# Attention train of a decoder layer: scores three steps behind the query products and the turn five, in place of four and six

### What does this kernel compute?

```python
hq = (q @ Wq).reshape(Bq, Lq, D_K, N_HEADS)
attn = jnp.einsum('bidn,bjdn->bijn', hq, hk)
idx = Lq - 1 - jnp.arange(Lq)[:, None] + jnp.arange(Lk)[None, :]
b_full = jnp.einsum('bidn,jdn->bijn', hq, head_r)
attn = attn + jnp.take_along_axis(b_full, idx[None, :, :, None], axis=2)
...
attn = jax.nn.softmax(attn, axis=2)
out = jnp.einsum('bijn,bjdn->bidn', attn, hv)
hw = jax.nn.sigmoid(q @ head_w)
out = out * hw[:, :, None, :]
```

### What was edited?

Unit m's scores are taken in step m+3 and its turn and values in step m+5. The distance between the two stays two steps. The constants below follow from the two numbers: the train has 21 steps in place of 22, VectorE evicts the first five query products in place of the first six, the second banks for position products serve three steps in place of four, and the normalisation and routing stay where they were as counted from the end of the train. The rings (seven of queries, four of position products, three of fetched positions) keep their sizes.

```diff
         NP = NU // 2
-        SCORES, VALUES = 4, 6
+        SCORES, VALUES = 3, 5
         STEPS = NP + VALUES
         HALF = PAIRS - 1 + VALUES
```

### What did one profiled run look like?

How to read it: one execution, slowest core, us unless ns; L and a number is a source line. 1 busy time by engine, 2 the same in 40 slices (tenths; PEclk the granted TensorE clock), 3 DMA queues, 4 the chain that set the end, 5 groups by cost and what they waited for, 6 DMA issues and landing times.

```text
span 316.7 us, 7206 instructions
## 1 busy us (share of the span) xinstructions
PE 280.4 (89%) x2516; PEld 193.1 (61%) x2516; DVE 214.3 (68%) x866; ACT 176.8 (56%) x519; POOL 188.7 (60%) x207
## 2 busy tenths in 40 slices
PE   2985949899999849879999999986989999999997
PEld 0874415864456724457777777876866437944496
DVE  5479999999999475575566566985783476524311
ACT  3269624478555404389989898986572535123300
POOL 3129897996983032379788778898640199128600
PEclk9999788999999978999999999996899999999999
DMA  7920000000000353877466645574200760085001
GB/s 220 288 70 1 1 1 0 4 0 0 1 0 3 81 151 119 242 235 231 143 192 180 198 145 182 170 201 96 63 0 2 205 161 0 7 239 159 0 2 33
DMA packets 28261, 31.88 MB, mean 101 GB/s; under 512 B 5632, under 2 KB 20416, under 8 KB 28224
## 3 DMA queue, kind: packets, MB, share of 16 engines
q1 hardware_dynamic: 27936, 31.34, 33.9%
q10 hardware_dynamic: 288, 0.07, 0.1%
HBM read 20.94 MB, written 10.45 MB: 99 GB/s over the span
## 4 chain that ended last, share of the span: by engine, by line
PE 56%; DVE 27%; ACT 9%; POOL 3%; issue 3%; DMA 1%; DVEq 0%; POOLq 0%
PE ps L1646 8%; PE ps L1595 6%; PE ps L1629 6%; PE ps L1631 6%; PE ps L1543 5%; DVE ps L1085 5%; PE ps L1407 5%; DVE ps L1088 5%; PE ps L1522 5%; DVE ps L1077 4%; ACT region L876 4%; PE ps L1583 4%; DVE region L1094 4%; PE ps L1563 4%; PE ps L1469 2%
## 5 line engine op out<-in xcount | busy, mean ns | idle before, releaser
L876 ACT ACTIVATE region<-region,nmax 128x120 f32<-128x120 f32 x128 | 48.8, 385 | 6.6 <-DVE nmax L1185 6.6
L641 POOL TENSOR_TENSOR region<-region,maskadd 128x480 f32<-128x480 f32 x32 | 42.0, 1333 | 13.6 <-DMA region<-rel_rows 13.6
L1595 PE MATMUL ps<-hvo,region 120*128 120x128 f32 x256 | 34.8, 286 | 5.7 <-DVE region L1208 3.7
L1595 PEld LDWEIGHTS ps<-hvo,region 120*128 120x128 f32 x256 | 31.6, 196 | 8.4 <-DVE region L1208 4.9
L676 POOL TENSOR_TENSOR region<-region,hvo 128x512 f32<-128x512 f32 x22 | 27.4, 1269 | 15.4 <-DMA hvo<-pw_rows 13.1
L1306 DVE TENSOR_TENSOR region<-hk,ps 128x512 f32<-128x512 f32 x28 | 19.2, 685 | 24.8 <-ACT hk L888 24.8
L888 ACT ACTIVATE hk<-ps 128x512 f32<-128x512 f32 x28 | 16.7, 595 | 32.9 <-PE ps L1631 32.8
L656 POOL TENSOR_TENSOR region<-region,rden 128x480 f32<-128x480 f32 x32 | 32.0, 1000 | 2.5
L1085 DVE TENSOR_REDUCE ps<-ps 128x8 f32<-128x96 f32 x128 | 33.1, 259 | 0.0
L1088 DVE TENSOR_TENSOR ps<-region,ps 128x80 f32<-128x80 f32 x128 | 30.7, 240 | 0.4 <-POOL region L564 0.3
L1077 DVE TENSOR_TENSOR ps<-region,ps 128x80 f32<-128x80 f32 x128 | 30.2, 236 | 0.0
(11 more groups left out here) (171 smaller groups left out, 546.9 us busy)
## 6 DMA issues: line engine op xcount, KB each, us to landing
rel_rows<-region SPq DMA_DIRECT2D x32, 302.0 KB, 3.1
region<-rel_rows SPq DMA_DIRECT2D x64, 120.0 KB, 3.0
hvo<-pw_rows SPq DMA_DIRECT2D x8, 256.0 KB, 5.0
region<-in_W SPq DMA_DIRECT2D x2, 512.0 KB, 4.3
hvo<-pw_rows SPq DMA_DIRECT2D x4, 224.0 KB, 4.2
hvo<-pw_rows SPq DMA_DIRECT2D x4, 192.0 KB, 4.1
hvo<-pw_rows SPq DMA_DIRECT2D x4, 160.0 KB, 4.3
xs<-in_x SPq DMA_DIRECT2D x2, 256.0 KB, 3.6
```

The lines of the kernel that those rows point to most:

```text
L641: nc.gpsimd.tensor_tensor(rel[:, m % 3, half, :, :].rearrange("p k (j b) -> p k j b", b=2), rel[:, m % 3, half, :, :].rearrange("p k (j b) ...
L876: ins = nc.scalar.activation(pbuf[:, k % 4, b, :], pbuf[:, k % 4, b, :], ACT.Exp, bias=nmax[:, c:c + 1], accum_out=rsum[:, c:c + 1])
L1595: ins = nc.tensor.matmul(ps[:, Y_BANK, bl * C:(bl + 1) * C], pT[:, k % 4, bl, :], hvo[:, g * GB + bl, q, place * C:(place + 1) * C], start ...
```

### What were the times without the change?

| what | value |
| --- | --- |
| time, median of 3 | 316.97 us |
| the profiled execution: its own time, its span | 318.48 us, 316.7 us |
| PE, DVE, ACT, POOL busy over the span | 89%, 68%, 56%, 60% |
| of 10 us, 150 to 160: PE, DVE, ACT, POOL | 10.00, 6.09, 8.70, 8.03 us |
| of 10 us, 170 to 180 | 10.00, 6.40, 8.70, 8.11 us |
| of 10 us, 130 to 140 | 8.25, 6.55, 5.17, 6.09 us |
| of 10 us, 210 to 220 | 6.41, 7.22, 7.54, 9.30 us |
| share of the DMA engines, 130 to 140 and 170 to 180 | 0.90, 0.58 |

### What happened to the run time?

New time over old: 1.0378, so slower.

The changed kernel takes 328.52 us (median of four runs, 327.98 to 329.83) against 316.91 us before: slower by a ratio of 1.0378, with a 95% interval of 1.0343 to 1.0413. The profiled execution took 327.98 us, its span is 326.2 us.

What follows compares the result with a forecast made beforehand. TensorE was taken to bound the full steps at 6.40 us each. No gain at the start, about +1.5 us of moved work and +2.5 us for the DRAM loop, on 316.91 us before, gave 321.0 us, range 316.9 to 325.5.

Steps and rivals of the forecast that it cites:

- The full steps: Loop through DRAM takes 12.95 to 13.65 us against two steps of 12.80; +1 to +5 us, 2.5 added.
- The small term: In the full-step loop, the fetch through DRAM: about 4.3 us until the DMA engines fall idle; 5 us gives 13.65.
- every late step was priced alike: Each of eleven steps loses 0.1 to 0.4 us, with TensorE waiting for VectorE.
- the moved work: One unit's position products (2 x 0.7 us) and projection (about 0.9 us) move into a step near the tail: about +1.5 us.
- The start: No gain: GpSimd still waits 11.30 us for the first fetch, and the first turn stays near 143 us.
- The strongest way to the other side: Fetch in time, moved work fills TensorE's idle 3.6 us (210-220 us): 315 us; faster by over 0.3% at 0.13.
- The one step fewer: In the tail, within the way to the other side: one shorter tail step saves about 2 us.

### Why the prediction had the direction right and the size wrong

The forecast was 321.0 us with a range up to 325.5; measured were 328.52 us. Slower was right, but the loss is nearly three times the 4 us foreseen.

**The main cause is the detour of the position products through DRAM, which has two steps of time where it had three.** A masking on GpSimd waits for the fetch, and VectorE, ScalarE and TensorE wait behind it. With nothing but the fetch issued right after the unit's own stores, the changed kernel took 318.28 us, within 2 us of the 316.29 us of the kernel before on the same chip. With nothing but the fetch issued one step later, the kernel before took 325.64 us. So the shorter slack alone makes most of the loss, 9.35 us in the second of these runs, and the new overlap of steps and the shorter start make at most the 1.99 us that are left in the first; the changed kernel lost 11.6 us.

**The full steps: the mechanism right, one term too small.** The forecast held the loop from a sum over eviction, fetch and masking to a later sum, 12.95 to 13.65 us, against two steps of 12.80, and took 2.5 us for eleven steps. The way from the value products of unit 1 to those of unit 8 went from 44.83 to 47.74 us, +2.91: on average 0.42 us for each of seven steps, just above the 0.1 to 0.4 us foreseen. The steps were uneven, from 6.40 to 7.47 us. The small term is the fetch. Its 4.3 us ran only until the DMA engines fell idle; in seven full steps of the changed kernel GpSimd began the masking 4.44 to 5.47 us after the fetch was issued, 4.94 us on average, close to the 5 us behind the upper end. That the four fetches of a unit occupy their queue for 1.82 us says little about this. The Trainium skill (Perfetto Trace Analysis, section "DMA Instruction — HWDGE (DVE, Sync)") says that the time a profile gives for such an instruction ends when the sequencer that issues it has sent its semaphore, without the movement of the data. The trace agrees, with 1.82 us on the queue and 5.47 us to the use.

**The step that failed: every late step was priced alike, at 0.1 to 0.4 us, also those that carry the normalisation.** There GpSimd, which takes its instructions in order, has the inverse root behind the masking and a scaling. In the kernel before the masking was done early and the root ran right behind its variance, at 201.83 us. In the changed kernel the variance was ready at 205.26 us, the masking waited for its fetch and held GpSimd until 207.76, and the root came at 208.94. VectorE waited 4.05 us, ScalarE 2.97 us and TensorE 2.98 us, and the work behind ran at a granted clock of 0.52 from 212 to 218.2 us. Not all of that is new: over the whole way from unit 8 to unit 12 the clock was 0.84, against 0.87 in the kernel before. On this way the kernel lost 6.16 us, the largest term, for which the forecast had the moved work and a few steps at 0.1 to 0.4 us. Of it, 4.10 us went with the earlier fetch. With the root put ahead of the masking, and the fetches left late, the stretch got 2.14 us shorter and the kernel took 324.59 us. So about half of those 4.10 us hang on the place of the root; that the rest hangs on the late maskings around it is the difference of the two and was not tested by itself.

**The moved work: size about right, as far as it can be told.** Foreseen were +1.5 us for one unit's position products and a projection that come later, although the forecast counted 2.3 us of work there (twice 0.7 and 0.9 us) and gave no reason for the smaller figure. With the earlier fetch 2.06 us stayed between units 8 and 12. That figure also holds some waits of GpSimd for late fetches (1.22, 0.81 and 0.51 us) and one of TensorE (1.62 us); the runs do not part them.

**The start: no gain was right, no loss was wrong.** The wait for the first fetch stayed (10.87 us against 11.30), as foreseen. But TensorE, with less to do ahead, waited 1.41, 2.06 and 1.01 us between 133 and 140.3 us, and its granted clock then was 0.52 until 146.5 us, against 1.00 before. The profiled executions of the three kernels with the scores three steps behind lost 1.0 to 1.6 us up to unit 1 (34.60 to 35.15 us against 33.59); the kernel before with its fetch one step later lost none (33.36 us). No run kept TensorE busy there, so that the clock makes this loss is read from the rows and not tested.

**The strongest way to the other side** was that moved work would fill TensorE's idle 3.6 us in the tail. It did not. Between the value products of units 8 and 12 TensorE stood still for 3.85 us before, for 6.03 us after the change, and for 4.50 us even with the earlier fetch; it waits there for VectorE and ScalarE (1.88 and 1.70 us in the kernel before), which the moved work does not help. The one step fewer saved nothing either: from unit 12 to unit 15 both kernels take 17.88 us.

### What carries over to other kernels?

Before shortening a software pipeline, add up each loop that leaves the chip's engines (evict, store, fetch, use) and hold it against the steps that are left. Count a fetch from its issue to its use (4.94 us on average here) and not to the moment the DMA engines fall idle (4.3 us). If the loop has no room, move the issue before moving the use. Then look at what stands behind the late instruction on its in-order engine: here the late maskings, with a 1 us inverse root behind one of them, cost 4.10 us around one normalisation, against 2.91 us in seven full steps. A loop that is short by 0.4 us a step shows as waits on an engine that is not the busiest: GpSimd was busy for 9.01 of 13.50 us from 146.5 to 160 us.

### What did the runs show of the hardware?

TensorE's clock fell after rather short waits. From 132 to 140 us it was busy 3.74 of 8.00 us, its longest single wait that of 2.06 us, and from 140 to 146.5 us the granted clock was 0.52 though it was busy 6.27 of 6.50 us; projection and scores there took 1.91 and 2.07 us where they take 1.02 and 1.16 us in a full step. In the kernel before, waits of 1.27, 0.98 and 0.35 us at the same place left the clock at 1.00. The Trainium skill (TensorE: Matmul & The Clock Gate, section "HAM oscillation — how this bites in real kernels") tells of a kernel whose matmul groups wait for DMAs and start again at the lower clock each time. The trace agrees at 140 and at 212 us: in both places the chain of waits behind TensorE's goes back to a fetch.

The distance from a fetch's issue to its use was not one number: over the eleven fetches issued from 138.79 to 206.54 us in the changed kernel, each waited for by GpSimd, it went from 4.30 to 5.47 us, with DMA engines busy about half of the time (0.51 from 146.5 to 160 us).
